# Expert results of the first half evicted from PSUM by ScalarE, and the weight copy placed first in a job's turn

**Profiler page.** The page is one execution under the profiler, slowest core; times in us unless marked ns, Lnnn a source line. Parts: engine busy times, 40 slices in busy tenths (PEclk is TensorE's granted clock), DMA queues, the critical chain, the costliest instruction groups (busy, mean ns, idle before and its releaser), DMA issues.

```text
span 3191.7 us, 61272 instructions
## 1 busy us (share of the span) xinstructions
PE 2925.6 (92%) x22760; PEld 1644.5 (52%) x22760; DVE 2309.3 (72%) x5246; ACT 1720.9 (54%) x2529; POOL 1314.8 (41%) x1685
## 2 busy tenths in 40 slices
PE   7888599999999999999899899989899999999998
PEld 4433123334433334433334433323788998999877
DVE  7877398887778887799997778851486334555598
ACT  2322456665457665466565456666455665666422
POOL 6756212223521224511214757724402774333375
PEclk9989799999999999999999999999999999999999
DMA  4833613222212221302313325313525775555576
GB/s 165 208 114 94 132 36 59 49 49 68 85 30 59 59 60 52 93 17 55 59 42 107 111 70 154 108 42 121 153 88 164 242 226 164 165 163 155 152 231 199
DMA packets 282497, 350.92 MB, mean 110 GB/s; under 512 B 61308, under 2 KB 239116, under 8 KB 281948
## 3 DMA queue, kind: packets, MB, share of 16 engines
q1 hardware_dynamic: 251324, 271.80, 31.8%
q0 software_dynamic: 30208, 71.87, 7.3%
q10 hardware_dynamic: 672, 3.34, 0.4%
HBM read 206.51 MB, written 139.21 MB: 108 GB/s over the span
## 4 chain that ended last, share of the span: by engine, by line
PE 49%; DVE 15%; ACT 12%; POOL 6%; issue 4%; DMA 2%; SPq 1%; POOLq 0%; ACTq 0%; DVEq 0%
ACT P L1581 12%; PE PB L1108 12%; DVE mx L1402 10%; PE PB L1036 8%; PE PB L1123 8%; PE PB L983 5%; PE PB L1006 5%; PE PB L1019 4%; PE PB L1049 4%; POOL yg L1772 2%; PE PB L1093 2%; POOL x_slots L1759 1%; PE PB L1072 1%; POOL P L1709 1%; DMA yg<-y_slots,sidu 1%
## 5 line engine op out<-in xcount | busy, mean ns | idle before, releaser
L1402 DVE TENSOR_REDUCE mx<-PB 128x1 f32<-128x512 f32 (+3 forms) x2560 | 1392.9, 602 | 260.8 <-PE PB L983 189.5
L1581 ACT ACTIVATE P<-PB 128x1024 f32<-128x1024 f32 (+3 forms) x1280 | 1085.9, 893 | 721.2 <-PE PB L1019 717.4
L983 PE MATMUL PB<-KO,QO 64*128 64x512 bf16 (+3 forms) x2560 | 763.7, 356 | 84.8 <-DVE mx L1402 59.3
L1036 PE MATMUL PB<-P,V 128*17 128x512 f32 (+3 forms) x5120 | 607.7, 547 | 18.5 <-POOL P L1709 18.5
L1006 PE MATMUL PB<-QO,KO 64*128 64x512 bf16 (+3 forms) x2560 | 528.6, 357 | 50.0 <-ACT P L1581 25.9
L983 PEld LDWEIGHTS PB<-KO,QO 64*128 64x128 bf16 x2560 | 200.9, 94 | 720.4 <-DVE mx L1402 557.6
L1019 PE MATMUL PB<-QO,KO 34*128 34x512 bf16 (+3 forms) x2560 | 500.5, 354 | 2.1 <-DMA QO<-nh 2.0
L1709 POOL TENSOR_SCALAR_AFFINE_SELECT P<-P 128x256 f32<-128x256 f32 x512 | 205.3, 411 | 605.7 <-ACT P L1581 601.1
L1108 PE MATMUL PB<-xT,ws 128*128 128x128 f32 x3432 | 434.2, 277 | 3.2 <-ACT xT L1632 3.1
L1108 PEld LDWEIGHTS PB<-xT,ws 128*128 128x128 f32 x3432 | 409.9, 193 | 3.9 <-ACT xT L1632 3.8
L1123 PE MATMUL PB<-W,haT 128*128 (+1 forms) x1400 | 370.1, 387 | 29.8 <-DVE haT L1500 21.6
(11 more groups left out here) (173 smaller groups left out, 3302.2 us busy)
## 6 DMA issues: line engine op xcount, KB each, us to landing
xq<-x_slots SPq DMA_DIRECT2D x286, 128.0 KB
qk_parts<-pt SPq DMA_DIRECT2D x192, 128.0 KB, 2.4
KO<-qk_parts SPq DMA_DIRECT2D x192, 128.0 KB, 4.6
y_slots<-yo SPq DMA_DIRECT2D x191, 128.0 KB
QO<-qk_parts SPq DMA_DIRECT2D x64, 256.0 KB, 4.1
rden<-rden_rows SPq DMA_DIRECT2D x256, 64.0 KB
y_slots<-mx SPq DMA_DIRECT2D x95, 128.0 KB
v_rows<-vst SPq DMA_DIRECT2D x16, 544.0 KB, 3.6
```

The lines of the kernel that those rows point to most:

```text
L983: mm = pe.matmul(PB[:, bank, 0:n], QO[half, k3, j, 128 * t:128 * t + 128], KO[half, k3, j, 512 * kc:512 * kc + n], start=True, stop=True)
L1036: mm = pe.matmul(PB[32 * j:32 * j + 17, 7, c0:512], V[:, g % 2, kt, 17 * j:17 * j + 17], P[:, pbuf(g, i, j // 2), j % 2, 0:n], start=kt == ...
L1402: dve.tensor_reduce(mx[:, j, t, kc:kc + 1], PB[:, u.bank[item], 0:n], AX.X, ALU.max).then_inc(s["mx"], 1)
L1581: act.activation(P[:, pbuf(g, i, p), :, 0:n], PB[:, 2 * p:2 * p + 2, 0:n], ACT.Exp, scale=0.25).then_inc(s["exp"], 1)
```

**Timings so far.**

- time, median of 3 (lowest to highest): 3187.4 us (3184.84 to 3188.61)
- profiled execution, its own time: 3193.45 us
- its span: 3191.7 us
- TensorE busy: 2925.6 us (92%)
- VectorE busy: 2309.3 us (72%)
- ScalarE busy: 1720.9 us (54%)
- GpSimd busy: 1314.8 us (41%)
- granted clock, mean: 0.969
- first half's expert jobs: from about 2242 to 2642 us of the span

**Task.**

```python
def reference(x, qkv_w, ..., gate_w, gate_bias, w1, w2, w3, ws1, ws2, ws3, c, wmod):
    ...                                     # mod, layernorm, causal attention, its residual
    h = _layernorm(x, axis=-1) * (1 + cb) + sb          # x: (4, 2048, 256)
    x = x + gb * _L0_ffn_ref(h, ...)
    return x

def _L0_ffn_ref(h, gate_w, gate_bias, w1, w2, w3, ws1, ws2, ws3):
    x = h.reshape(-1, 256)                               # n = 8192 tokens
    tidx, tw = _route(x, gate_w, gate_bias)              # 4 of 16 experts for each token
    combine = jnp.zeros((n, 16), x.dtype).at[jnp.arange(n)[:, None], tidx].add(tw)
    g = jnp.einsum('nh,eih->nei', x, w1)                 # 256 -> 192 for each expert
    u = jnp.einsum('nh,eih->nei', x, w3)
    hact = jax.nn.silu(g) * u * combine[:, :, None]
    y = jnp.einsum('nei,ehi->nh', hact, w2)              # 192 -> 256
    shared = jnp.einsum('ni,hi->nh', jax.nn.silu(x @ ws1.T) * (x @ ws3.T), ws2)
    return (y + shared).reshape(b, s, h)
```

**Patch.** For the first 143 jobs the eviction of the down result (`jdown`) leaves VectorE's program and enters ScalarE's, as an activation with Copy. From job 143 on VectorE does it as before; it waits once for the 143 evictions of ScalarE. In the common list of steps the weight copy `jw` now stands ahead of `jdown` in a turn; only ScalarE acts on `jw`.

```diff
--- before.py
+++ after.py
@@ -390,13 +390,13 @@
             if not o.has("jload", n):
                 o("jload", n)
         for m in range(n0, n1 + 3):
+            if m < n1 and jobs[m][0] == "x":
+                o("jw", m)
             if n0 <= m - 3:
                 o("jdown", m - 3)
                 if jobs[m - 3][0] == "s":
                     o("fin", jobs[m - 3][2])
             if m < n1:
-                if jobs[m][0] == "x":
-                    o("jw", m)
                 o("jin", m)
                 if jobs[m][0] == "s":
                     o("xload", m)
@@ -1498,14 +1498,12 @@
                         q.wait_ge(s["dn"], n - 1)
                     dve.tensor_tensor(haT[0:IH, k, 1, :], sl[0:IH, k, 128:256], PB[128 - IH:128, 2 + k, 128:256], ALU.mult)
                     dve.tensor_tensor(haT[:, k, 0, :], sl[:, k, 0:128], PB[:, 2 + k, 256:384], ALU.mult).then_inc(s["ha"], 1)
-                elif name == "jdown":
+                elif name == "jdown" and at[0] >= NI[0]:
                     (n,) = at
                     k, bank, (kind, p, i) = n % YO, 4 + n % 2, jobs[n]
                     q.wait_ge(s["dn"], n + 1)
-                    if n >= YO:
-                        q.wait_ge(*y_last[n - YO])
-                    else:
-                        q.wait_ge(s["nm"], 32)
+                    q.wait_ge(*y_last[n - YO])
+                    q.wait_ge(s["yo"], NI[0])
                     if kind == "x":
                         dve.tensor_copy(yo[k], PB[:, bank, 0:256]).then_inc(s["yo"], 1)
                     else:
@@ -1608,6 +1606,15 @@
                     for lo, hi in ((0, 6), (6, 12), (12, NE)):
                         for f in (0, 1):
                             act.dma_start(W2[f][0:(128, IH)[f], lo:hi], w2[128 * f:128 * f + (128, IH)[f], lo:hi]).then_inc(s["l_ew2"], 16)
+                elif name == "jdown" and at[0] < NI[0]:
+                    (n,) = at
+                    k = n % YO
+                    q.wait_ge(s["dn"], n + 1)
+                    if n >= YO:
+                        q.wait_ge(*y_last[n - YO])
+                    else:
+                        q.wait_ge(s["nm"], 32)
+                    act.activation(yo[k], PB[:, 4 + n % 2, 0:256], ACT.Copy).then_inc(s["yo"], 1)
                 elif name == "jw":
                     (n,) = at
                     k, (kind, p, i) = n % 2, jobs[n]
```

**Effect.** New time over old: 0.998, so close to no change.

| | before | after |
|---|---|---|
| time, median of 16 runs each | 3189.47 us | 3181.94 us |
| lowest to highest | 3181.17 to 3194.56 | 3173.29 to 3188.43 |
| ratio after to before, 95% interval | | 0.998 (0.9972 to 0.9988) |
| span of the profiled execution | 3191.7 us | 3179.0 us |
| VectorE busy | 2309.3 us | 2263.5 us |

The change makes the kernel 7.5 us (0.2%) faster; by the interval of the ratio it is between about 4 and 9 us. The two profiled executions are 12.7 us apart, more than the medians: 4.1 us of it lie ahead of the experts (the first gate matmul starts at 2246.1 us before and at 2242.0 us after), where the two programs are the same. So the stretches are compared from marks inside the kernel: the first gate matmul, VectorE's reciprocal that begins the routing, its cast that ends the routing, and the last eviction of the first half.

A forecast was written before the change was run, and what follows sets the result against it. The prediction took TensorE to bound most of the stretch, and VectorE 15 to 20 of 43 routing jobs, giving 6 to 8 us; with lesser steps the sum was about -8 us, so 3179.5 us, range 3173.5 to 3187.0.

The forecast's parts named there:

- moving the copy gives nothing there: First half's jobs outside the routing, 2440 to 2640 us: TensorE binds, so an eviction taken off VectorE gives nothing.
- 15 to 20 jobs as bound by VectorE: Routing stretch, 2320 to 2440 us: 15 to 20 of 43 jobs, at 0.418 us each, give 6 to 8 us.
- the stretch would not recover all of its loss: Routing stretch: about 14 us lost, not all regained, since steps of 0.693 us stay too long without the copy.
- the new copy at 0.384 us: ScalarE at full pace: 8.2 copies add 3.1 us to 11.77 of 20, staying under 15; TensorE should not feel it.
- The strongest way to the other side: ScalarE waits at copies, xT comes late: 0.1 us for each of 143 jobs, 3194 us; slower by over 0.2%: 0.08.
- a late down result no longer holds the weights: ScalarE's order: with the weight copy first, a late down result does not delay the weights; no size given.
- the second half can start earlier since its scatter does: End of routing: the second half's scatter starts earlier, so the next stage can start earlier too; no size given.

**Why the prediction was right.**

**The cause.** The gain of 7.5 us comes from the copy of 0.417 us for each job that VectorE no longer does while it also routes the second half. That stretch of 41 jobs fell from 115.6 to 106.9 us, and the stretches ahead of it and behind it stayed at 73 and 206 us. With ScalarE evicting and an addition of 0.418 us that waits for no matmul and no store put in the copy's place on VectorE, the stretch went back to 115.2 us and the kernel to 3187.94 us, against 3189.45 for the kernel before. With only jobs 22 to 71 evicted by ScalarE the kernel took 3181.91 us, as with all 143; with only the other 93 it took 3188.05 us. A second set of runs of the same two kernels had them 4.9 us apart (3188.31 and 3183.39).

**What bounds each stretch.** The prediction said that TensorE bounds the first half's jobs and that moving the copy gives nothing there, except while the routing runs. The windows show it: at 2600 us 150 matmuls in 20 us in both kernels, with VectorE busy for 7.85 us before and 4.90 after. In two windows of the routing VectorE was busy for 19 of 20 us and TensorE issued 122 and 124 matmuls; at the same times it now issues 133 and 144.

**The size.** It counted 15 to 20 jobs as bound by VectorE, at 0.418 us each, and so -8 us with 3179.5 us forecast. The count was right: before, 18 of the 41 turns of the routing were over 2.55 us where TensorE alone takes 2.42. The product of 18 and 0.417 us is 7.5 us and meets the measured 7.5, but that it does so closely is luck, since the saving was not 0.417 us in each. In a turn that VectorE fills without a gap it was 0.34 us (3.51 to 3.17 us), for the bar of the copy overlaps that of the step ahead of it in the profile, and in the turn of job 37 it was nothing (2.85 us both times). In four other turns it was 0.7 to 1.3 us, more than one copy. One of them suggests how: in the five turns ahead of job 57 the profile has no wait of VectorE before the change and a wait of 0.4 to 0.5 us in each after it, so VectorE came to that turn late before, and the lag of several turns was paid in one. The largest saving was 2.17 us, in the turn behind the reciprocal. Between the marks of the one pair of profiles the sum is 8.7 us, and a part of that isn't the copy's length but TensorE's clock, as the last section tells.

**What does not come back.** It said that the stretch would not recover all of its loss, since four routing steps of 0.693 us are too long for a turn without the copy as well. At 2.42 us the 41 jobs would take 99 us; they took 115.6 and take 106.9. Ten turns are still too long, but few of them for steps of 0.693 us: most routing steps are shorter, from 0.17 us up. In four of the ten the steps take 0.49 to 0.65 us, and with two products of 0.29 us they still exceed 2.42 us (one takes 3.17); a fifth has four steps of 0.68 to 0.69 us (3.75), and another holds the end of the 3.35 us reciprocal (3.92).

**ScalarE.** It priced the new copy at 0.384 us from the silu of the same shape and expected under 15 us busy of 20. The copy took 0.376 us and ScalarE is busy for 13.76 us of 20 at full pace, 2.0 us more where 3.1 had been added up. The strongest way to the other side, 0.1 us lost in most of 143 jobs, did not come about: 83 jobs behind the routing took 206.0 us against 205.7. It came about in one turn: just behind the routing a store's landing made ScalarE wait 3.4 us, and TensorE 1.8 us behind it. Before the change VectorE waited 3.6 us at this place and TensorE 1.0, and jobs 61 to 65 took 13.5 us where they now take 14.2, so the move costs 0.7 us there. The Trainium skill says in Perfetto Trace Analysis, Optimizing Scalar/DVE Operations, that handing work to Scalar may make sense if DVE is saturated; the trace agrees, with the limit that it paid while the routing filled VectorE (19 of 20 us) and not elsewhere. The Trainium skill, in VectorE: DVE Perf Modes, the section on the TRN2 errata, has cycle formulas for a PSUM source by which the 256 columns are estimated at 392 ns on VectorE (376 cycles at 0.96 GHz) and 357 ns on ScalarE (428 at 1.2 GHz); the trace has 417 and 376, so the order of the two agrees and both are longer here.

**Two lesser steps.** That a late down result no longer holds the weights was given without a time, and no run shows that it pays. With the eviction put first the kernel took 3185.3 and 3182.83 us in two sets of runs, beside 3181.94 and 3183.39 with the weights first, and the routing stretch kept its 106.9 us in one of the two profiles (108.5 with a dip of the clock in the other). In the one turn where a store holds the eviction, TensorE lost 1.8 us when ScalarE waited 3.4 us and 3.0 to 3.1 when it waited 4.6 or 4.7, and the longer wait came with either order. That the second half can start earlier since its scatter does is true only in part: the last scatter was issued 12.7 us earlier in the profile (2627.5 to 2614.8 us), as the routing was, but in both kernels it was issued 13 us ahead of the last eviction (2640.8 and 2628.2 us), behind which the second half's loads go out, and TensorE then waits 6.1 and 6.0 us for them. So the scatter does not show as a limit; the second half starts earlier because the first ends earlier.

**What to carry to other kernels.**

Moving work off an engine pays only in the turns that this engine makes longer than the bottleneck's; count those turns in the trace by the time from one job to the next. Here they are 18 of 143, and the busy shares (TensorE 92%, VectorE 72%) don't show them. Their number times the length of the moved work is a rough estimate and no more: single turns gained from 0 to 1.3 us for a copy of 0.417, and one gained 2.2. The test that settles it is a filler of the same length without the wait: if the time comes back, the engine's time was the cause. The receiving engine needs its spare time in every turn (ScalarE had 8 of 20 us idle), and it takes over the waits of the moved work too: here one wait for a store cost TensorE 1.8 us. That the order on ScalarE matters for this is not shown.

**What the runs showed of the hardware.**

TensorE's clock fell for a moment behind a stall in some executions and not in others of like programs, and the stretch shows it. Before the change, behind the 3.35 us reciprocal, TensorE was busy for 2.26 of 5 us and then ran at a mean granted clock of 0.66 (between its levels of 1.2 and 2.4 GHz):
```profile
2320.00:2325.00 5.00, 2.26 (x17) 1.97 (x16) 4.89 (x7) 3.70 (x7) 0.00 (x0) 1.00 0.04 14
2325.00:2330.00 5.00, 5.00 (x25) 4.61 (x24) 4.29 (x15) 1.50 (x3) 0.00 (x0) 0.66 0.38 117
```
After, at its reciprocal:
```profile
2315.00:2320.00 5.00, 2.73 (x21) 2.39 (x20) 4.89 (x6) 4.97 (x10) 0.00 (x0) 1.00 0.26 76
2320.00:2325.00 5.00, 4.87 (x36) 4.57 (x37) 4.64 (x15) 2.38 (x7) 0.00 (x0) 1.00 0.29 85
2325.00:2330.00 5.00, 5.00 (x40) 4.70 (x39) 3.44 (x14) 3.43 (x8) 0.00 (x0) 1.00 0.35 105
```
25 matmuls in 5 us in place of 40 are 1.9 us lost (15 of 0.125 us). The kernel with the eviction first had such a dip (0.83 for 10 us) in one profile and none in the stretch in the other: 108.5 against 106.9 us, from the same program, 1.6 us. Of the profiles with VectorE still carrying a copy's time in the reciprocal's turn (the kernel before, the one with the filler, the one with ScalarE evicting jobs 22 to 71) all three had a dip in the stretch; of the five with ScalarE evicting there two had one. So between 1 and 2 us of the 8.7 between the marks may be clock. Where both profiles have the dip, the stretch took 108.5 us with ScalarE evicting throughout and 115.2 to 115.6 with VectorE carrying the copy or a filler of its length, 6.7 to 7.1 us apart, which is nearer to the copy's own share. Whether the shorter stall makes the dip rarer, or chance did, is open.

The dip follows a stall elsewhere too. Just behind the routing TensorE stood still for 3.0 us for the xT of ScalarE in the first profile of the kernel with the eviction first, and the granted clock was 0.80 and 0.86 in the 5 us windows from there; in the second profile it stood still for 3.1 us and the clock stayed at 1.00. The first took 1.6 us longer over five jobs.

The totals spread more than the change moved them: 16 executions of the changed program lie between 3173.29 and 3188.43 us, so one run of each kernel would not have told 7.5 us. The stretches between marks told it in one profile: 106.9 us in three executions with ScalarE evicting.
